# One fused cross-attention and expert layer: the null product in four pieces, constants later, rows normalised ahead of router steps, rows asked for between two halves of weights

## The edit

The null product is made in four pieces of 8 heads and one half of the depth, the first two after the first half of Wq; the second half of Wq is loaded ahead of the second half of the value weights. The constants of GpSimd that came behind the product are made in units 1 and 2. ScalarE splits the second half of the key weights at the end of unit 1. In the last group TensorE's tall side task (the router logits) stands ahead of the weighing. VectorE normalises the first tile's rows ahead of the coefficients, computes positions behind the key copy, and the early counts one unit later. SyncE asks for the rows of tiles 1 to 3 between the first and the second half of tile 1's weights, and in the second round waits for the rows of tile (1, 1) before it asks for that tile's second half.

```diff
@@ -412,7 +412,7 @@
             return len(units) - by_dve, by_dve
 
         N_ROWS, N_MASK, N_SMALL = 6, 2, 5
-        HEADS_MADE, NULLS_MADE, PRODUCT_MADE, FILLING_MADE, CONSTANTS_MADE = 8, 9, 10, 19, 31
+        HEADS_MADE, NULLS_MADE, PRODUCT_MADE, FILLING_MADE, CONSTANTS_MADE = 8, 9, 13, 22, 34
         HALF = INNER // 2
         PIECES = (slice(0, P), slice(P, HALF), slice(HALF, INNER))
         Q_NULLS = 2
@@ -447,8 +447,8 @@
             load_q(0)
             load_kv(wv_raw, INNER, 0, wv_in[0])
             sp.dma_start(nk_row[:, :], null_kv[0:1, :].broadcast_to([P, DH])).then_inc(nk_in, 16)
+            load_q(1)
             load_kv(wv_raw, INNER, 1, wv_in[1])
-            load_q(1)
             sp.dma_start(x_sb[:, GT:2 * GT, :], group(x, 1)).then_inc(x_in[1], 16)
             sp.wait_ge(turned, 2)
             load_context(1)
@@ -520,10 +520,12 @@
             rows(0, 0, reused=False)
             sp.wait_ge(early_ready, 1)
             sp.wait_ge(proj_k, UNITS)
-            weights(0, 1, reused=False)
+            e = expert_of(0, 1)
+            first_weights(e, 0, 1, reused=False)
             sp.wait_ge(early_ready, 2)
             for j in range(1, NB):
                 rows(0, j, reused=False, listed_rows=16 * GT * (NG - 1))
+            second_weights(e, 0, 1, reused=False)
             for j in range(2, NB):
                 weights(0, j, reused=False)
             rows(1, 0)
@@ -534,6 +536,7 @@
             first_weights(e, 1, 1)
             sp.wait_ge(tables_ready, 2)
             rows(1, 1, listed_rows=16 * B)
+            sp.wait_ge(xs_in[1], 32)
             second_weights(e, 1, 1)
             with sp.Fori(1, NU // NB - 1) as i:
                 for ahead, j in ((0, 2), (0, 3), (1, 0), (1, 1)):
@@ -588,39 +591,48 @@
             make(pool.memset(head_one[:, :], 0.0))
             for half in range(2):
                 make(pool.memset(head_one[half * DH:half * DH + 1, :], 1.0))
-            pool.wait_ge(x_split_ready, 2)
             make(pool.memset(null_p[:, :, :], 0.0))
             pool.wait_ge(nk_in, 16)
-            pool.wait_ge(wq_in[1], 16)
-            make(pool.tensor_tensor(nk_prod, wq_raw.rearrange("p k (h d) -> p (k h) d", h=H),
-                                    over(nk_row[:, :], 1, KD * H), ALU.mult))
-            make(pool.memset(nv_diag[:, :, :], 0.0))
...
-            make(pool.memset(keep_scan[:, :, 0:1], 0.0))
+            pool.wait_ge(x_split_ready, 2)
+            for part in range(2):
+                pool.wait_ge(wq_in[part], 16)
+                for k in range(KD):
+                    heads = slice(k * H + part * HP, k * H + (part + 1) * HP)
+                    make(pool.tensor_tensor(nk_prod[:, heads, :],
+                                            wq_raw[:, k, part * HALF:(part + 1) * HALF].rearrange("p (h d) -> p h d", d=DH),
+                                            over(nk_row[:, :], 1, HP), ALU.mult))
+
+            def value_constants():
+                make(pool.memset(nv_diag[:, :, :], 0.0))
...
+                make(pool.memset(filling[:, :], 0.0))
+                make(pool.iota(token_i[:, :], [[P, B]], base=0, channel_multiplier=1))
+                make(pool.iota(filling[:, TOKEN:TOKEN + 1].bitcast(I32), [[1, 1]], base=NO_TOKEN,
+                               channel_multiplier=0))
+
+            def router_constants():
+                make(pool.memset(ones_bf[:, :], 1.0))
...
+                make(pool.memset(keep_scan[:, :, :], 1.0))
+                make(pool.memset(keep_scan[:, :, 0:1], 0.0))
+
             def low_parts(raw, split, high, low, first):
                 for c in range(2):
                     pool.wait_ge(high, first + c)
@@ -675,6 +687,10 @@
                     list_rows(g - 2)
                 if hp == 1 and not last:
                     norm_x(g + 1)
+                if n == 1:
+                    value_constants()
+                if n == 2:
+                    router_constants()
                 if hp == 2 and 0 < g < NG - 1:
                     power(rstd_a, avar_ready, apow_done, g)
                 if hp == 4 and 0 < g < NG - 1:
@@ -1045,9 +1061,13 @@
                     project_k(n + 1)
                 if n + 1 == UNITS:
                     hidden(0, 0, 0, FC // 2)
+                last = n // HP == NG - 1
+                if last:
+                    tall_side(n)
                 if n >= 1:
                     weigh(n - 1)
-                tall_side(n)
+                if not last:
+                    tall_side(n)
                 if n == 0:
                     pe.wait_ge(wv_low, 2)
                     pe.wait_ge(cols_ready, 1)
@@ -1248,8 +1268,6 @@
                     high_kv(wv_raw, wv_split, PIECES[2], wv_high)
                 if n == 1:
                     high_wout()
-                    act.wait_ge(wk_in[1], 48)
-                    high_kv(wk_raw, wk_split, PIECES[2], wk_high)
                 if n == 2:
                     act.wait_ge(wq_in[1], 16)
                     high_q(PIECES[2])
@@ -1264,6 +1282,9 @@
                         take_tall(ps_d, 1)
                     take_v(unit)
                 side(n)
+                if n == 1:
+                    act.wait_ge(wk_in[1], 48)
+                    high_kv(wk_raw, wk_split, PIECES[2], wk_high)
                 if n == UNITS - 3:
                     router_exp(NG - 1)
                 if n % HP == 0 and n > 0:
@@ -1636,9 +1657,10 @@
                     if hp == 5:
                         label_rows(g - 1)
                     if hp == 6:
+                        norm_rows(0, 0)
                         coefficients(g - 1)
-                        positions()
                     if hp == 7:
+                        early_counts()
                         early_experts()
 
             def after_keys(n):
@@ -1663,8 +1685,7 @@
                         sum_moments()
                         sum_variances()
                 if g == NG - 1 and hp == 6:
-                    norm_rows(0, 0)
-                    early_counts()
+                    positions()
 
             def after_side(n):
                 g, hp = divmod(n, HP)
```

More of the change, by code:

```diff
@@ L622, in _ @@
-            make(pool.memset(keep_scan[:, :, :], 1.0))
-            make(pool.memset(keep_scan[:, :, 0:1], 0.0))
+            pool.wait_ge(x_split_ready, 2)
[6 more added lines that the diff above has]
+                                            over(nk_row[:, :], 1, HP), ALU.mult))
@@ new lines, in value_constants @@
+            def value_constants():
+                make(pool.memset(nv_diag[:, :, :], 0.0))
+                for half in range(2):
+                    v = nv_diag[half * DH:(half + 1) * DH]
+                    make(pool.affine_select(out=v, in_=v, compare_op=ALU.not_equal, fill=1.0, base=-half,
+                                            pattern=[[-2, HP], [1, ROWS_EACH]], channel_multiplier=0))
+                make(pool.memset(rows_of[:, :], 1.0))
+                make(pool.affine_select(out=rows_of[:, :], in_=rows_of[:, :], compare_op=ALU.is_ge, fill=0.0,
+                                        base=0, pattern=[[-ROWS_EACH, GT]], channel_multiplier=1))
+                make(pool.affine_select(out=rows_of[:, :], in_=rows_of[:, :], compare_op=ALU.is_ge, fill=0.0,
+                                        base=ROWS_EACH - 1, pattern=[[ROWS_EACH, GT]], channel_multiplier=-1))
+                make(pool.memset(filling[:, :], 0.0))
+                make(pool.iota(token_i[:, :], [[P, B]], base=0, channel_multiplier=1))
+                make(pool.iota(filling[:, TOKEN:TOKEN + 1].bitcast(I32), [[1, 1]], base=NO_TOKEN,
+                               channel_multiplier=0))
@@ new lines, in router_constants @@
+            def router_constants():
+                make(pool.memset(ones_bf[:, :], 1.0))
+                make(pool.memset(before[:, :], 1.0))
+                make(pool.affine_select(out=before[:, :], in_=before[:, :], compare_op=ALU.is_ge, fill=0.0,
+                                        base=-1, pattern=[[1, P]], channel_multiplier=-1))
+                make(pool.iota(iota_i[:, :], [[1, NS]], base=0, channel_multiplier=0))
+                make(pool.memset(ones_e[:, :], 1.0))
+                make(pool.memset(same_row[:, :], 0.0))
+                rows = same_row[:, :].rearrange("p (b r) -> p b r", b=GT)
+                for b in range(GT):
+                    make(pool.affine_select(out=rows, in_=rows, compare_op=ALU.not_equal, fill=1.0, base=-b * ROWS_EACH,
+                                            pattern=[[0, GT], [-1, ROWS_EACH]], channel_multiplier=1))
+                make(pool.memset(keep_scan[:, :, :], 1.0))
+                make(pool.memset(keep_scan[:, :, 0:1], 0.0))
```

## The program it belongs to

```python
# x (16,128,256), ctx (16,128,192); 16 heads of 64; 8 experts, F = 1024
def attn(x, ctx):
    x = layer_norm(x, g_norm)
    q = x @ Wq; k, v = split(ctx @ Wkv)
    k = concat([null_k, k]); v = concat([null_v, v])     # one null key and value per head
    p = softmax(q @ k.T * 64**-0.5)                      # masked, per head
    return layer_norm((p @ v) @ Wout, g_out)
x = x + tanh(g_xattn) * attn(layernorm(x), ctx)
h = layernorm(x)
e = argmax(h @ Wr); p_max = max(softmax(h @ Wr))         # one expert per token
x = x + tanh(g_ffn) * p_max * (gelu(h @ W1[e] + b1[e]) @ W2[e] + b2[e])
```

## Where the time went without the edit

| what | before |
|---|---|
| median of 3 | 480.64 us |
| profiled execution's own time | 479.95 us |
| its span | 478.2 us |
| TensorE (PE) busy | 457.1 us, 96% of the span |
| VectorE (DVE) busy | 313.0 us, 65% |
| ScalarE (ACT) busy | 230.2 us, 48% |
| GpSimd (POOL) busy | 149.1 us, 31% |
| granted TensorE clock, mean | 0.999 |
| moved by DMA | 79.13 MB, mean 165 GB/s |

### One profiled run, no edit

The page is one execution under the profiler, slowest core; times in us unless marked ns, Lnnn a source line. Parts: engine busy times, 40 slices in busy tenths (PEclk is TensorE's granted clock), DMA queues, the critical chain, the costliest instruction groups (busy, mean ns, idle before and its releaser), DMA issues.

```text
span 478.2 us, 10593 instructions
## 1 busy us (share of the span) xinstructions
PE 457.1 (96%) x3647; PEld 392.7 (82%) x3647; DVE 313.0 (65%) x895; ACT 230.2 (48%) x863; POOL 149.1 (31%) x163
## 2 busy tenths in 40 slices
PE   6699999999999999999999999898998999999994
PEld 6587888788888887887887888697897999999994
DVE  4898876667898687899589898976762322321221
ACT  3556645555665565565555556461441313323321
POOL 3576432134423126622215422241240111101101
PEclk9999999999999999999999999999999999999999
DMA  8933878767000001000001014057979999999950
GB/s 243 299 106 122 250 249 287 247 223 235 2 2 1 1 1 47 1 1 1 2 1 46 2 46 153 2 166 239 353 252 336 380 377 358 334 358 339 327 209 19
DMA packets 62469, 79.13 MB, mean 165 GB/s; under 512 B 6155, under 2 KB 54734, under 8 KB 62417
## 3 DMA queue, kind: packets, MB, share of 16 engines
q1 hardware_dynamic: 60592, 74.19, 47.8%
q0 software_dynamic: 1728, 4.23, 2.4%
q10 hardware_dynamic: 96, 0.04, 0.0%
HBM read 55.99 MB, written 22.99 MB: 165 GB/s over the span
## 4 chain that ended last, share of the span: by engine, by line
PE 83%; DVE 8%; DMA 3%; ACT 2%; issue 2%; POOL 1%; SPq 1%; DVEq 0%; POOLq 0%; ACTq 0%
PE ps_acc L845 10%; PE ps_a L770 8%; PE ps_acc L988 8%; PE ps_c L998 7%; PE ps_s L988 7%; PE ps_b L780 7%; PE ps_b L998 7%; PE ps_d L754 6%; PE ps_c L877 5%; PE ps_s L823 5%; PE ps_b L864 3%; PE ps_c L864 3%; PE ps_s L816 2%; DMA wq_raw<-in_L_xattn_Wq_dram 1%; DMA rows_list<-stage,pos_i 1%
## 5 line engine op out<-in xcount | busy, mean ns | idle before, releaser
L657 POOL TENSOR_TENSOR probs<-probs,recip 128x512 f32<-128x512 f32 x64 | 67.3, 1052 | 178.4 <-DVE recip L1776 178.3
L1183 ACT ACTIVATE probs<-ps_s,nmax 128x128 f32<-128x128 f32 x256 | 90.3, 365 | 61.1 <-DVE nmax L1762 61.1
L845 PE MATMUL ps_acc<-wout_split,oT 128*128 128x256 f32 x384 | 54.2, 290 | 0.7 <-DVE oT L1796 0.5
L689 POOL DMA_INDIRECT out_dram<-y_sb,xs_sb x20 | 20.0, 1000 | 106.8 <-DVE y_sb L1835 96.3
L770 PE MATMUL ps_a<-x_split,wq_split 128*128 128x512 f32 x192 | 52.1, 406 | 1.0 <-DVE x_split L1346 1.0
L1753 DVE TENSOR_REDUCE rowmax<-ps_s 128x4 f32<-128x512 f32 x64 | 43.9, 687 | 13.1 <-PE ps_s L823 10.9
L1183 ACT ACTIVATION_READ_ACCUMULATOR probs<-ps_s,nmax 128x1 f32 x256 | 52.3, 204 | 0.0
L845 PEld LDWEIGHTS ps_acc<-wout_split,oT 128*128 128x128 f32 x384 | 47.7, 189 | 4.8 <-DVE oT L1796 1.7
L1278 ACT ACTIVATE hT<-ps_acc,b_cur 128x128 f32<-128x128 f32 x80 | 22.7, 369 | 52.4 <-PE ps_acc L988 47.8
L780 PE MATMUL ps_b<-wv_split,ctx_split 128*128 128x512 f32 x140 | 40.0, 415 | 2.8 <-DVE wv_split L1381 2.8
L1278 ACT ACTIVATE hT<-ps_s,b_cur 128x128 f32<-128x128 f32 x72 | 20.6, 368 | 44.4 <-PE ps_s L988 39.8
(11 more groups left out here) (246 smaller groups left out, 787.8 us busy)
## 6 DMA issues: line engine op xcount, KB each, us to landing
w_sb<-in_L_ffn_W_dram SPq DMA_DIRECT2D x40, 1024.0 KB, 7.9
rows_list<-filling SPq DMA_DIRECT2D x8, 2210.0 KB, 8.9
xs_sb<-rows_list SPq DMA_DIRECT2D x21, 130.0 KB, 4.2
b_sb<-in_L_ffn_b_dram SPq DMA_DIRECT2D x20, 128.0 KB, 8.7
x_sb<-in_x_dram SPq DMA_DIRECT2D x4, 512.0 KB, 6.1
ctx_sb<-in_ctx_dram SPq DMA_DIRECT2D x4, 384.0 KB, 4.1
wq_raw<-in_L_xattn_Wq_dram SPq DMA_DIRECT2D x2, 512.0 KB, 7.2
wout_raw<-in_L_xattn_Wout_dram SPq DMA_DIRECT2D x1, 1024.0 KB, 11.3
```

Of the source, the lines that this page charges most:

```text
L657: pool.tensor_tensor(part, part, over(recip[:, half, :], 2, P), ALU.mult).then_inc(probs_ready, 1)
L845: ins = pe.matmul(ps_acc[:, b * D:(b + 1) * D], oT[:, o, b * P:(b + 1) * P], wout_split[:, w, hp, :], start=(hp == 0 and b % 2 == 0 and i ...
L1183: ins = act.activation(probs[n % 2][:, half * GT + b, :], ps_s[:, half * GP + b * P:half * GP + (b + 1) * P], ACT.Exp, bias=nmax[:, half, ...
```

## Timing with the edit

Run time went up by 1.0%.

The changed kernel took 485.93 us (median of 4 executions, 485.26 to 487.43) against 480.9 us before (480.28 to 481.5): ratio 1.0102, 95% interval 1.008 to 1.0124, so about 5 us slower.

A forecast was written before the change was run, and what follows sets the result against it. The prediction took TensorE to bound the kernel, with time won only where its few waits shrink. It summed 480.6 - 1.2 - 0.4 + 0.6 - 0.4 - 1.4 = 477.8 us, range 475.6 to 479.8 us.

The forecast's parts named there:

- Pieces of the product: Early: GpSimd's null product in four pieces shortens TensorE's 2.77 us wait for the value weights' low parts; 1.2 us won.
- the way to the other side: GpSimd's pieces and VectorE's splits alternate (+0.7 us), other early and router gains vanish, second weights late (+0.8 us): 482.0 us; slower 0.06.
- Key-weight split of ScalarE moved back: Early: moving ScalarE's split of the second key-weight half behind its unit frees the 0.79 us tall-copy wait; 0.4 us counted.
- Logits ahead of the weighing: Last group: ScalarE still copies the weighed output first, so the tall copy comes later; the 0.49 us wait grows about 0.6 us.
- Rows normalised first, positions later: Last group: opens the 1.26 us wait, but positions then delay the output's low part; 0.4 us won.
- Rows asked for between the weight halves: Switch to the experts: asking for rows before second-half weights removes TensorE's wait for normalised rows; 1.4 us won.

## Looking back

### Why the prediction was wrong

**The main cause was missing from the sum.** The prediction foretold 477.8 us and the change took 485.93 us. It counted five terms and none for GpSimd's constants, which the change moves out of the head of the kernel into units 1 and 2, and it gave no reason for leaving them out. They cost about 4.7 us, nearly the whole loss. With the constants alone put back in the changed kernel it took 481.25 us; with the late constants alone added to the kernel before it took 485.68 us, ratio 1.0111 (1.0061 to 1.0161). These medians come from series in which the kernel before took 480.9 us once and 480.52 us once, so such differences are good to some 0.4 us.

**How they cost it.** GpSimd does its work in order, and the first group of constants (3.5 us, from 48.05 to 51.56 us) pushes the normalising and key-weight split of unit 2 back: the split starts at 53.64 instead of 51.91 us. The second group follows and ends at 60.16 us. VectorE, also in order, has eight steps in unit 3 behind one wait for the last constant. It used to reach them at 57.42 us with the constants long made; now it stands idle 1.85 us in front of them, and its first step then runs beside GpSimd's normalising and takes 1.17 instead of 0.34 us. Behind these steps stands the low part of the weighed output. TensorE idles 2.46 us for it and starts that output product 3.47 us later than before (64.21 against 60.74 us); one unit earlier it was 0.17 us late (51.86 against 51.69 us). Moving only the reader one unit later, with GpSimd as late as ever, brought the time to 482.88 us: the waiting reader is about 3 us of the cost. Putting only the first group back gave 482.33 us and a wait of 1.35 us. The wait is also wider than the data need: the constant that the first of the eight steps reads was made by 49.53 us, and the one that the third reads by 57.19 us, but the wait counts all the constants. No run tells what a narrower wait would give.

The lag built in units 2 and 3 is 3.3 us; the medians differ by 4.7 us. Where the rest comes stays open, with two candidates. One is a fall of the granted clock: in the profiled execution with the late constants alone on the kernel before, it fell to 0.50 behind this wait, and the following stretch took 1.65 us longer. The profiled execution of the changed kernel, the fastest of four, has full clock there. The other three have mean clocks of 0.985 or 0.986 instead of 0.992, but one of them took only 0.17 us longer. The other candidate is the expert stage: from the last output product to the last group of expert matmuls the profiled execution of the changed kernel fell back from 3.18 to 5.31 us behind the kernel before. With the constants put back the lag there went from 0.41 to 1.98 us, and a fall of the clock accounts for that (32 matmuls took 5.46 instead of 3.83 us).

**Pieces of the product (predicted 1.2 us won): no gain came.** The prediction expected four short pieces in place of GpSimd's one long product to take 1.2 us off TensorE's 2.77 us wait for the value weights. They did free VectorE's row-maximum step (0.17 instead of 2.46 us), but they came early enough to meet its weight splits, which stretched from 2.16 to 5.38 us, and a 2.34 us wait for Wq's low part took the old wait's place. The prediction named this turn-taking as the way to the other side, priced it at 0.7 us, and gave it little weight. (That side adds up to 482.1 us from its own terms, not 482.0 us.) The Trainium skill, page "SBUF — State Buffer", section "Who interferes with whom", says that a VectorE instruction with two SBUF inputs contends with a GpSimd instruction that reads SBUF, for a shared pair of ports that is an exclusive lock; this trace agrees, with the two key-weight splits at 3.22 instead of 1.02 us.

From the first Q projection to the scores of unit 1 the profiled execution of the changed kernel needed 17.10 us (12.93 to 30.03 us) and that of the kernel before 15.44 us (13.81 to 29.25 us). Most of this loss is the clock and not the pieces: it fell in the new wait, and six matmuls took 2.90 instead of 1.63 us, while the profiled execution of the kernel before had no fall. With the product in one piece and the constants put back the clock fell too, and the stretch took 17.23 us, against 17.55 us with the constants alone put back. In whole times that is 480.67 against 481.25 us, which the intervals don't separate. So the runs show neither the gain nor a loss from the pieces.

**Key-weight split of ScalarE moved back (predicted 0.4 us): the gain came, but from which edit is not shown.** The 0.79 us wait is gone. TensorE went from 0.78 us late at unit 1's scores to 0.24 us early at the tall copy; a 0.35 us wait for the values follows, so that 0.66 us is kept at the next output product (42.62 against 42.50 us). With the late constants alone, where ScalarE's split stands as before, this wait also shrank, from 0.79 to 0.27 us. So the constants' move can have had part in it.

**Logits ahead of the weighing (predicted 0.6 us lost): right.** The wait grew from 0.49 to 0.96 us, 0.5 us lost.

**Rows normalised first, positions later (predicted 0.4 us won): right, mis-sized.** The 1.26 us wait went, a new one of 0.57 us for the output's low part came, as argued; the lag behind the kernel before fell from 3.94 us (303.32 against 299.38) to 3.19 us (313.34 against 310.15), so 0.75 us won.

**Rows asked for between the weight halves (predicted 1.4 us won): the wrong wait was read, and the gain was given back.** The prediction put TensorE's longest wait for normalised rows, 1.4 us, at the switch to the experts. It stands at a later tile, at 362.10 us, and is unchanged in the changed kernel (1.36 us at 365.72 us). The wait at the switch was 0.81 us, and that one went: the scatter landed in 3.67 instead of 6.67 us and the lag fell to 2.30 us at the second tile's hidden product (331.50 against 329.20 us), 0.9 us won. The prediction had the scatter share the queues with the second-half weights. The profile lists the scatter under queue q0 and the weights under q1; what it shows is that the scatter landed sooner without a second half asked for 1.8 us ahead of it. That half is now asked for at 329.14 instead of 316.77 us, right ahead of the third tile's first weights (330.90 us). These took 9.29 us to land and were late by 1.01 us, and further waits of 0.73 and 0.52 us for rows came behind them. The prediction asked only whether the delayed half would be in time for the expert tile that needs it, not what it does to the next tile's first half. With the asks put back as well the time was 481.06 against 481.25 us: in sum, nothing that the runs can tell.

### What to carry to other kernels

Work moved off the front of an idle-looking helper engine is not free: the question for each moved item is who reads it first, at what time that reader arrives, and what stands behind the reader in its own order. Here 7.5 us of small constants, moved in two groups on an engine that was 31% busy, stopped VectorE for 1.85 us and TensorE for 2.46 us. Cutting a blocking instruction into pieces helped the short step that it had blocked (0.17 instead of 2.46 us), but the pieces began where the other engine had its own long steps, and these stretched by 3.2 us. When a load is delayed for another, the sum needs the next load in the queue too. And a total of waits has to be taken apart by time before one edit is credited with it: the 1.4 us wait counted on here stood 34 us behind the stage that the edit touched.

### What the runs showed of the hardware that was not expected

The granted clock did not follow the length of a wait. It stayed at full level behind TensorE's 2.77 us wait in the kernel before and behind 2.46 us in unit 3 of the changed one. It fell to half (1.2 GHz) in or behind waits of 2.34 us in the changed kernel (from 18 us on, before the wait had ended), 2.98 us in the kernel with constants and product put back, and 2.51 us with the late constants alone, where an equally long wait of 2.51 us 39 us earlier had left it up. It also fell behind two short waits close together, 1.36 and 0.60 us, at an expert tile of the run with the constants put back (from 364 us), while the same two waits left it up in the profiled executions of the kernel before and of the changed kernel. What decides it stays open.

Because of it executions of one kernel differ. Of the 25 executions of the kernel before that were measured beside four of the runs, four had a mean clock of 0.999 and took 478.6 to 479.17 us; the others had 0.989 to 0.996 and took 479.8 to 481.92 us. The profiled execution of the kernel before, with 0.999, is thus one of the rare ones without a fall, and part of what it shows as a difference to another profile is the clock. The kernel with the late constants alone ranged from 482.98 to 487.24 us; that its range has the same reason is not shown.
